# The relative-position attention's loop: the mask of each row's next key moves from one matmul per head, behind the scores, to narrow matmuls ahead of them

## The chip, the cores and the metric

The kernel runs on one core of a Trainium2 chip. The metric is the device time of one execution in microseconds (us). The median of three executions before the change is 651.2 us (650.03 to 652.45).

## The reference

Four layers are applied to x of 8 sequences x 256 tokens x 128 features: a gated linear attention, a mixture of experts, an attention with relative positions, and the mixture of experts again. Only the third, called the second attention here, matters for the change. It has 16 heads of 8 features:

```python
term1 = jnp.einsum('bhqd,bhkd->bhqk', Q, K)
term2 = jnp.einsum('bhqd,kd->bhqk', Q, r)
term3 = jnp.einsum('hd,bhkd->bhk', u, K)[:, :, None, :]
term4 = jnp.einsum('hd,kd->hk', v, r)[None, :, None, :]
scores = (term1 + term3 + _rel_shift(term2 + term4)) / jnp.sqrt(jnp.asarray(dk, dtype=x.dtype))
attn = jax.nn.softmax(scores, axis=-1)
out = jnp.einsum('bhqk,bhkd->bqhd', attn, V).reshape(B, S, H * dv)
```

`_rel_shift` pads a column of zeros and reshapes, so row q takes its positions in one way for keys up to q, in another way for keys from q+2 on, and key q+1 (the row's next key) gets no position term at all.

## The kernel before, in words

The engines are programmed separately (`@block.tensor`, `@block.vector`, `@block.scalar`, `@block.gpsimd`, `@block.sync`) and meet at semaphores. Each engine takes its own instructions in the order written. PE is TensorE, DVE is VectorE, ACT is ScalarE, POOL is GpSimd.

**The units.** The second attention is cut into 64 units. A unit is one sequence, one half of its 128 query rows (`qt` 0 or 1) and a group of four heads (`hg` 0 to 3). Four units make a tile (all 16 heads of 128 rows); tiles of `qt` 0 and of `qt` 1 take turns, so there are 16 tiles in 8 pairs. The loop bodies hold 16 units; every unit k uses the PSUM banks 2(k%2) and 2(k%2)+1 for `main`, the scores of 4 heads x 256 keys, and bank 4 for `other`, the scores of the 128 keys of the diagonal block in the other way of taking positions.

**The next key.** In the diagonal block the scores for keys after the row carry -1e30 on key q+1. It is added by one more matmul into the same PSUM place: `cb[:, 0]` is the identity and `cb[:, 1]` holds -1e30 one right of the diagonal, both 128x128 bf16. For `qt` 0 this place lies in `main` (line 712, four matmuls a unit), for `qt` 1 in `other` (line 734, four a unit). The next key's own term comes in later by itself (`nsd`, `vnext`, `esm`).

**PE's step k** issues, in this order: on every fourth step (k % 4 == 0, from unit 8 on) `turn_out`, four transposes of finished outputs into bank 4 (line 785); `scores` of unit k; `turn` of unit k-2, eight transposes of its exponentials (line 753); `weigh` of unit k-3, their products with the values, in four groups of 32 output rows (line 770, `tile_position=(0, VW * a)`). `scores` runs `other_side` first and `all_keys` second, except on the steps with `turn_out`, where `all_keys` comes first because bank 4 is taken.

**DVE's unit** is: `copy_predicated` of the diagonal block from `other` into `main` (line 1193, the pick, signalled by `s_pick`), the maximum over the keys (line 1196), on every fourth unit the copy of the transposed outputs out of bank 4 (line 1221, after line 785), the negative maximum (line 1200, `s_nmax`), a small subtraction on every fourth unit (line 1232), the copy of the weighted sums (line 1241), and on every fourth unit the denominators (lines 1212 and 1214).

**ACT's unit** is: two copies of the transposed exponentials of unit k-2 (line 1429, `s_col`), then four exponentials of unit k, one per head (line 1422, `s_exp`), and on every fourth unit one small exponential (line 1444).

**The waits that matter.** `other_side` waits until the pick of the unit before has read bank 4. `all_keys` waits, ahead of heads 0 and 2, until the first two and then the last two exponentials of unit k-2 have read the same two banks. Line 1193 waits for the last score matmul of its unit, line 1422 for line 1200.

Of the kernel before, what the change touches and what calls it, by code (L numbers as in the profile page):

```python
# [16 lines left out]
P = 128  # L17
# [3 lines left out]
QT = SEQ // P  # L21
# [20 lines left out]
STK = 2 * HALF  # L42
HG = 4
UPB = QT * (H // HG)
UNITS = BATCH * UPB
BODY = 2 * UPB
VW = 32
# [38 lines left out]
def build_program(nc, x_in, weights, spread_w, consts, rows, positions, row96,  # L86
                  token_ids, clear_row, w1, w2, w3, w1s, w2s, w3s, out, last_phase=4):
    with ExitStack() as ctx:
        def sb(name, shape, dt=F32):
            return ctx.enter_context(nc.sbuf_tensor(name, shape, dt))  # L90

        def signal(name, start=0):
            return Signal(ctx.enter_context(nc.semaphore(name)), start)
# [20 lines left out]
        cb = sb("cb", [P, 4, P], BF16)  # L114
# [65 lines left out]
        kst, qlo, qup = stacks[:, :, 0], stacks[:, :, 1], stacks[:, :, 2]  # L180
# [4 lines left out]
        PS = ctx.enter_context(nc.psum_tensor("PS", [P, 8, 512], F32))  # L185
# [80 lines left out]
        s_scores, s_pick, s_max, s_nmax = signal("s_scores"), signal("s_pick", 1), signal("s_max"), signal("s_nmax")  # L266
        s_exp = signal("s_exp", 8)
# [158 lines left out]
        def _(pe):  # L426
# [67 lines left out]
            for n in range(NT):  # L494
                if n % 4 == 0:
                    pe.wait_ge(a_y.sem, a_y.item(n // 4))
                ins = nc.tensor.transpose(PS[:, n // 4, (n % 4) * P:(n % 4 + 1) * P], yT[:, n * P:(n + 1) * P], ident)
                if n % 4 == 3:
                    ins.then_inc(a_yrow.sem, 1)
            for c in range(NC + 1):  # L500
                if c < NC:
                    turn_tiles(4, c, lambda n: yn[:, n], bank0=4)
                if c > 0:
                    pe.wait_ge(ln_cols[4].sem, ln_cols[4].item(c - 1))
                    for n in range(4 * (c - 1), 4 * c):
                        ins = nc.tensor.matmul(PS[:, n // 4, (n % 4) * P:(n % 4 + 1) * P], ynT[:, n * P:(n + 1) * P],
                                               W[:, W_O:W_O + D], start=True, stop=True)
# [155 lines left out]
            def attention():  # L663
# [3 lines left out]
                for c in range(NC + 1):  # L667

                    for j, w in enumerate((W_BQ, W_BS, W_BK) if c < NC else ()):
                        if c > 0:  # L670
                            pe.wait_ge(b_raw.sem, b_raw.item((c - 1) * 3 + j))
                        nc.tensor.matmul(PS[:, 4 + j], W[:, w:w + P], xT[:, c * CH:(c + 1) * CH],
                                         start=True, stop=True).then_inc(b_proj.sem, 1)
# [6 lines left out]
                    for n in range(4 * c - 4, 4 * c) if c > 0 else ():  # L680
                        for j, (ahead, w) in enumerate(((0, W_BQ), (1, W_BK), (0, W_BV), (1, W_BV))):
                            ins = nc.tensor.matmul(PS[:, j, n % 4 * D:(n % 4 + 1) * D],
                                                   xT[:, n * P + ahead:(n + 1) * P + ahead], W[:, w:w + D],
                                                   start=True, stop=True)
# [7 lines left out]
                def scores(i, k, tile_out):  # L692
                    u = i * BODY + k
                    k = k % BODY
                    par, qt, hg = k // UPB, (k // HG) % QT, k % HG
                    if k % UPB == 0:

                        pe.wait_ge(b_stack[par].sem, i * (16 * N_BATCH) + 16 * (N_CONST + N_BATCH))
                    q = slice(qt * P, (qt + 1) * P)
                    main = PS[:, 2 * (k % 2):2 * (k % 2) + 2].rearrange("p a (b j) -> p (a b) j", b=2)  # L700

                    def all_keys():

                        for a in range(HG):
                            h = HG * hg + a
                            if a % 2 == 0:

                                pe.wait_ge(s_exp.sem, s_exp.spare(u * HG + (a + 1), 2 * HG))
                            if qt == 0:
                                nc.tensor.matmul(main[:, a], qup[0:STK + 1, par, h, q], kst[0:STK + 1, par, h],  # L710
                                                 start=(a % 2 == 0), stop=False, skip_group_check=True)
                                ins = nc.tensor.matmul(main[:, a, 0:P], cb[:, 0], cb[:, 1],
                                                       start=False, stop=True, skip_group_check=True)
                            else:
                                ins = nc.tensor.matmul(main[:, a], qlo[0:STK, par, h, q], kst[0:STK, par, h],
                                                       start=(a % 2 == 0), stop=True, skip_group_check=True)
                        return ins

                    def other_side():

                        pe.wait_ge(s_pick.sem, s_pick.spare(u, 1))
                        if tile_out is not None:

                            pe.wait_ge(s_otc.sem, s_otc.item(tile_out))
                        for a in range(HG):
                            h = HG * hg + a
                            other = PS[:, 4, a * P:(a + 1) * P]
                            if qt == 0:
                                ins = nc.tensor.matmul(other, qlo[0:STK, par, h, q], kst[0:STK, par, h, q],  # L729
                                                       start=(a == 0), stop=True, skip_group_check=True)  # L730
                            else:
                                nc.tensor.matmul(other, qup[0:STK + 1, par, h, q], kst[0:STK + 1, par, h, q],
                                                 start=(a == 0), stop=False, skip_group_check=True)
                                ins = nc.tensor.matmul(other, cb[:, 0], cb[:, 1], start=False, stop=True,
                                                       skip_group_check=True)
                        return ins

                    if tile_out is None:
                        other_side()
                        ins = all_keys()  # L740
                    else:
                        all_keys()
                        ins = other_side()
                    ins.then_inc(s_scores.sem, 1)

                def turn(u, k):
                    k = k % BODY
# [10 lines left out]
                def weigh(i, k):  # L758
                    u = i * BODY + k
                    k = k % BODY  # L760
                    par, hg = k // UPB, k % HG
                    pe.wait_ge(s_col.sem, s_col.item(u * 2 + 1))
                    if k % UPB == 0:

                        pe.wait_ge(b_vring.sem, b_vring.item(i * 2 + par))
                    pe.wait_ge(s_avc.sem, s_avc.spare(u, 1))
                    for j in range(QT):
                        for a in range(HG):
                            h = HG * hg + a
                            ins = nc.tensor.matmul(PS[VW * a:VW * (a + 1), 7, 0:P],  # L770
                                                   vring[:, par, j, h * VW:(h + 1) * VW],
                                                   prT[:, k % 2, a, j * P:(j + 1) * P],
                                                   start=(j == 0), stop=(j == QT - 1), tile_position=(0, VW * a),
                                                   skip_group_check=True)
                    ins.then_inc(s_av.sem, 1)
# [12 lines left out]
                def step(i, k, u_min=None):  # L788

                    u = i * BODY + k  # L790
                    free_run = u_min is None
                    turns = k % HG == 0 and (free_run or u_min >= 8)
                    if turns:
                        turn_out(i, k, u_min)
                    if free_run or u_min < UNITS:
                        tile_out = i * (BODY // HG) + (k - 8) // HG if turns else None
                        if k >= BODY:
                            scores(i + 1, k - BODY, tile_out)
                        else:
                            scores(i, k, tile_out)  # L800
                    if free_run or 2 <= u_min < UNITS + 2:
                        turn(u - 2, k - 2)
                    if free_run or 3 <= u_min < UNITS + 3:
                        weigh(i, k - 3) if k - 3 < BODY else weigh(i + 1, k - 3 - BODY)

                for k in range(5):
                    step(0, k, k)
                with pe.Fori(0, UNITS // BODY - 1) as i:
                    for k in range(5, BODY + 5):
                        step(i, k)  # L810
                last = UNITS // BODY - 1
                for k in range(5, BODY + 5):
                    step(last, k, last * BODY + k)


                for n in range(NT):
                    if n % 4 == 0:
                        pe.wait_ge(t_on.sem, t_on.item(n + 3))
                    ins = nc.tensor.transpose(PS[:, n // 4, (n % 4) * P:(n % 4 + 1) * P], on[:, n], ident)
                    if n % 4 == 3:  # L820
                        ins.then_inc(b_on_turn.sem, 1)
                for n in range(NT):
                    if n % 4 == 0:
                        pe.wait_ge(b_on_col.sem, b_on_col.item(n // 4))
                    ins = nc.tensor.matmul(PS[:, 4 + n // 4, (n % 4) * P:(n % 4 + 1) * P], onT[:, n * P:(n + 1) * P],
                                           W[:, W_BO:W_BO + D], start=True, stop=True)
# [3 lines left out]
            if last_phase >= 3:  # L830
                attention()
# [854 lines left out]
```

## Time and profile before

| what | number |
|---|---|
| median of three executions | 651.2 us |
| the profiled execution | 651.45 us |
| its span | 649.6 us |
| PE, DVE, ACT, POOL busy over the span | 84%, 63%, 52%, 28% |
| the loop of 64 units | about 308 to 495 us of the span |
| granted TensorE clock in the loop, from 350 us on | 1.00 (its 2.4 GHz level) |

The page gives for each engine its busy time over the span; the other views give instructions one by one with start and length in us from the span's start. Matmul ends are modelled, so a matmul's length holds its way through the array, and what one costs in a stream is the distance between starts. In the loop PE, DVE and ACT are all near full, so it has to be read unit by unit.

### The profile page before, as it was taken

The numbers are of one execution on the slowest core, as the hardware profiler recorded it, in microseconds if no ns is written. First come the engines' busy times: TensorE is split into PE (matmuls) and PEld (weight loads), VectorE is DVE, ScalarE is ACT, GpSimd is POOL, SyncE is SP. The second block draws the span as 40 slices with busy tenths as digits, with TensorE's granted clock in tenths as the row PEclk, the third lists the DMA queues.
The fourth block names the chain that finished last, engine by engine and source line by source line (L and its number), as shares of the span: only waits on it lengthen the run. The fifth ranks groups of instructions, "written<-read, shape, count | busy, mean of one in ns | idle before, by whom it ended". The sixth has DMA issues, their size and how long they took to land.

```text
span 649.6 us, 13502 instructions
## 1 busy us (share of the span) xinstructions
PE 548.9 (84%) x4042; PEld 363.6 (56%) x4043; DVE 407.6 (63%) x1022; ACT 341.0 (52%) x734; POOL 180.7 (28%) x232
## 2 busy tenths in 40 slices
PE   2988568979999968364859999999997797999997
PEld 2322163545666545254748878778875354566654
DVE  4799774623333274995749999999995472333323
ACT  6311076223333355753648999999996622233331
POOL 0377600451222303763002121211111035133220
PEclk9999877999999996786789999999999799899999
DMA  8950000022111080249893754685200001211104
GB/s 296 343 99 0 1 1 1 26 57 35 35 36 30 10 159 9 105 154 209 232 137 68 116 81 79 90 120 82 41 3 1 1 21 60 36 34 32 35 10 131
DMA packets 79846, 48.95 MB, mean 75 GB/s; under 512 B 10980, under 2 KB 76066, under 8 KB 79804
## 3 DMA queue, kind: packets, MB, share of 16 engines
q1 hardware_dynamic: 77312, 44.26, 32.4%
q0 software_dynamic: 2496, 4.22, 1.9%
q8 instruction: 19, 0.31, 0.2%
q14 instruction: 19, 0.16, 0.1%
HBM read 32.17 MB, written 17.20 MB: 76 GB/s over the span
## 4 chain that ended last, share of the span: by engine, by line
PE 55%; DVE 17%; issue 8%; ACT 8%; SPq 6%; DMA 4%; POOL 1%; DVEq 0%; ACTq 0%; POOLq 0%
PE PS L610 8%; PE PS L753 7%; PE PS L590 6%; PE PS L595 6%; SPq L292 6%; PE PS L770 4%; PE PS L518 4%; PE PS L602 3%; ACT xn L1296 3%; PE PS L525 3%; DVE PS L899 3%; DVE arena L908 2%; PE PS L710 2%; PE PS L530 2%; DVE stats L853 1%
## 5 line engine op out<-in xcount | busy, mean ns | idle before, releaser
L1422 ACT ACTIVATE arena<-PS,nmax 128x256 f32<-128x256 f32 x256 | 101.3, 488 | 17.1 <-DVE nmax L1200 15.7
L1497 POOL DMA_INDIRECT token_out<-arena,slot_ids x46 | 45.2, 983 | 129.4 <-DVE arena L1055 129.4
L1196 DVE TENSOR_REDUCE mxs<-PS 128x4 f32<-128x1024 f32 x64 | 78.4, 1224 | 2.2
L1429 ACT COPY arena<-PS 128x512 f32<-128x512 f32 x128 | 70.8, 625 | 9.1 <-PE PS L753 9.1
L753 PE MATMUL PS<-C,arena 128*128 128x128 f32 x512 | 70.3, 281 | 1.1 <-ACT arena L1429 0.9
L1356 ACT COPY arena<-PS 128x512 f32<-128x512 f32 x46 | 27.0, 586 | 79.4 <-PE PS L602 79.4
L610 PEld LDWEIGHTS PS<-w3t,arena 128*128 128x128 f32 x368 | 44.5, 191 | 34.4 <-issue 34.4
L1055 DVE COPY arena<-PS 128x128 f32 (+1 forms) x46 | 13.4, 292 | 79.8 <-PE PS L610 79.8
L753 PEld LDWEIGHTS PS<-C,arena 128*128 128x128 f32 x512 | 56.5, 143 | 5.8 <-ACT arena L1422 1.0
L1193 DVE COPY_PREDICATED PS<-msk,PS 128x512 f32<-128x512 uint8 x64 | 44.1, 690 | 19.5 <-PE PS L729 8.9
L610 PE MATMUL PS<-w3t,arena 128*128 x368 | 52.6, 286 | 3.2 <-ACT arena L1356 3.2
L1491 POOL DMA_INDIRECT slot_rows<-xn,slotu x32 | 30.9, 966 | 82.7 <-DVE slotu L1019 73.6
L1482 POOL TENSOR_TENSOR arena<-arena 128x512 f32<-128x512 f32 x32 | 40.4, 1266 | 37.8 <-DVE arena L908 34.1
L590 PE MATMUL PS<-w,arena 128*128 x92 | 49.3, 618 | 0.0
L595 PE MATMUL PS<-w,arena 128*128 x92 | 48.0, 604 | 0.0
L1062 DVE TENSOR_TENSOR arena<-arena,PS 128x512 f32<-128x512 f32 x46 | 31.6, 688 | 25.0 <-PE PS L595 18.8
L1351 ACT ACTIVATE arena<-PS 128x512 f32<-128x512 f32 x46 | 27.5, 597 | 36.8 <-PE PS L590 36.8
L518 PEld LDWEIGHTS PS<-w3t,arena 128*128 128x128 f32 x256 | 33.7, 200 | 21.5 <-DVE arena L948 15.4
L431 PE MATMUL PS<-C,xn 128*128 128x128 f32 x80 | 19.6, 392 | 30.9 <-ACT xn L1296 30.9
L770 PE MATMUL PS<-arena 128*32 128x128 f32 x1024 | 41.4, 279 | 0.5 <-DVE arena L1241 0.5
L1343 ACT ACTIVATE arena<-PS 128x512 f32<-128x512 f32 x32 | 18.6, 597 | 44.2 <-PE PS L525 43.0
L518 PE MATMUL PS<-w3t,arena 128*128 128x128 f32 x256 | 37.1, 291 | 4.9 <-DVE arena L948 4.5
(155 smaller groups left out, 1057.8 us busy)
## 6 DMA issues: line engine op xcount, KB each, us to landing
arena<-query_parts SPq DMA_DIRECT2D x32, 192.0 KB
query_parts<-arena SPq DMA_DIRECT2D x12, 384.0 KB, 3.9
w<-w_dram SPq DMA_DIRECT2D x2, 2048.0 KB, 14.3
arena<-query_parts SPq DMA_DIRECT2D x32, 128.0 KB
arena<-key_parts SPq DMA_DIRECT2D x8, 384.0 KB
slot_rows<-crow SPq DMA_DIRECT2D x2, 1483.5 KB, 12.1
arena<-slot_rows SPq DMA_DIRECT2D x46, 64.5 KB, 1.9
w3t<-w_dram SPq DMA_DIRECT2D x8, 256.0 KB, 6.4
```

The lines of the kernel that those rows point to most:

```text
L518: ins = nc.tensor.matmul(PS[:, 4, t * P:(t + 1) * P], hT[:, k, t * P:(t + 1) * P], w3t[:, NE, k], start=(k == 0 and t == 0), stop=(k == KI ...
L590: nc.tensor.matmul(PS[:, k % 2], xrT[:, k], w12[:, e, 0:INTER], start=True, stop=True).then_inc(e_gate[f].sem, 1)
L595: nc.tensor.matmul(PS[:, 2 + k % 2], xrT[:, k], w12[:, e, INTER:2 * INTER], start=True, stop=True).then_inc(e_up[f].sem, 1)
L610: ins = nc.tensor.matmul(PS[:, 7, 0:P], ehT[:, k % 2, j * P:(j + 1) * P], w3t[:, e, j], start=(j == 0), stop=(j == KI - 1))
L753: ins = nc.tensor.transpose(PS[:, 5 + a // 2, ((a % 2) * QT + j) * P:((a % 2) * QT + j + 1) * P], pr[:, k % 2, a, j * P:(j + 1) * P], ident)
L770: ins = nc.tensor.matmul(PS[VW * a:VW * (a + 1), 7, 0:P], vring[:, par, j, h * VW:(h + 1) * VW], prT[:, k % 2, a, j * P:(j + 1) * P], star ...
L1193: nc.vector.copy_predicated(main[:, :, qt * P:(qt + 1) * P], msk[:, qt], PS[:, 4].rearrange("p (a j) -> p a j", a=HG)).then_inc(s_pick.sem, 1)
L1196: nc.vector.tensor_reduce(mxs[:, k % 2], main, AX_X, ALU.max).then_inc(s_max.sem, 1)
L1422: nc.scalar.activation(pr[:, k % 2, a], main[:, a], ACT.Exp, scale=SCALE, bias=nmax[:, (k // HG) % 2, h:h + 1]).then_inc(s_exp.sem, 1)
L1429: nc.scalar.copy(prT[:, k % 2, 2 * a:2 * a + 2].rearrange("p a t -> p (a t)"), PS[:, 5 + a])\
L1482: nc.gpsimd.tensor_tensor(zb[:, e], qT[:, bass.ts(c, CH)], hb[:, e % 4], ALU.mult)\
L1497: pool.indirect_dma_start(token_out[:, :], bass.IndirectOffsetOnAxis(ap=slot_ids[:, s:s + 1], axis=0), er[:, s], None, bounds_check=TOK - ...
```

## The change

The four (`qt` 0: in `main`; `qt` 1: in `other`) 128x128 mask matmuls behind the scores are gone. A new function `hide_next` writes the mask first, with `start=True`, and the score matmuls then add onto it (`start=False`); where the mask wrote nothing, they overwrite. The mask goes by groups of 32 rows: each matmul takes 32 columns of the identity as weights, writes 32 PSUM rows and only the 33 columns (32 in the last group) in which these rows have their next key, for all heads of one bank at once. For `qt` 0 that is two banks x four groups, with 2 heads x 33 columns each; for `qt` 1 it is one bank x four groups, with 4 heads x 33 columns each.

`hide_next` for unit k+1 is issued at the end of PE's step k, behind `weigh`. For `qt` 0 it waits there until all four exponentials of unit k-1 are done, which have read the same banks; for `qt` 1 until the pick of unit k is done. On `qt` 1 units whose step begins with `turn_out` (7 of 32) it does nothing, since bank 4 is taken, and the old mask matmuls stay. On `qt` 0 units whose step begins with `turn_out` the mask into `main` is issued ahead of `turn_out`.

```diff
                             if qt == 0:
-                                nc.tensor.matmul(main[:, a], qup[0:STK + 1, par, h, q], kst[0:STK + 1, par, h],
-                                                 start=(a % 2 == 0), stop=False, skip_group_check=True)
-                                ins = nc.tensor.matmul(main[:, a, 0:P], cb[:, 0], cb[:, 1],
+                                ins = nc.tensor.matmul(main[:, a], qup[0:STK + 1, par, h, q], kst[0:STK + 1, par, h],
                                                        start=False, stop=True, skip_group_check=True)
...
-                                nc.tensor.matmul(other, qup[0:STK + 1, par, h, q], kst[0:STK + 1, par, h, q],
-                                                 start=(a == 0), stop=False, skip_group_check=True)
-                                ins = nc.tensor.matmul(other, cb[:, 0], cb[:, 1], start=False, stop=True,
-                                                       skip_group_check=True)
+                                last = tile_out is None
+                                ins = nc.tensor.matmul(other, qup[0:STK + 1, par, h, q], kst[0:STK + 1, par, h, q],
+                                                       start=(a == 0 and not last), stop=last, skip_group_check=True)
+                                if not last:
+                                    ins = nc.tensor.matmul(other, cb[:, 0], cb[:, 1], start=False, stop=True,
+                                                           skip_group_check=True)
...
+                def hide_next(i, k, turns):
+
+                    u = i * BODY + k
+                    k = k % BODY
+                    qt = (k // HG) % QT
+                    if qt == 1 and turns:
+                        return
+                    if qt == 0:
+                        pe.wait_ge(s_exp.sem, s_exp.spare(u * HG + HG - 1, 2 * HG))
+                        places = [PS[:, 2 * (k % 2) + b].rearrange("p (a j) -> p a j", a=2) for b in range(2)]
+                    else:
+                        pe.wait_ge(s_pick.sem, s_pick.spare(u, 1))
+                        places = [PS[:, 4].rearrange("p (a j) -> p a j", a=HG)]
+                    for place in places:
+                        heads = place.shape[1]
+                        for g in range(P // VW):
+                            rows = slice(VW * g, VW * (g + 1))
+                            cols = slice(VW * g, min(VW * (g + 1) + 1, P))
+                            wide = cols.stop - cols.start
+                            nc.tensor.matmul(place[rows, :, cols], cb[:, 0, rows],
+                                             cb[:, 1, cols].rearrange("p (a j) -> p a j", a=1).to_broadcast([P, heads, wide]),
+                                             start=True, stop=False, tile_position=(0, VW * g), skip_group_check=True)
...
                         weigh(i, k - 3) if k - 3 < BODY else weigh(i + 1, k - 3 - BODY)
-
+                    if free_run or u_min + 1 < UNITS:
+                        hide_next(*((i, k + 1) if k + 1 < BODY else (i + 1, k + 1 - BODY)),
+                                  (k + 1) % HG == 0 and (free_run or u_min + 1 >= 8))
+
+                hide_next(0, 0, False)
```

## Rows read from the trace of the kernel before

**Rows 1.** The page, part 1: busy us and share of the span, count.

```profile
PE 548.9 (84%) x4042; PEld 363.6 (56%) x4043; DVE 407.6 (63%) x1022; ACT 341.0 (52%) x734; POOL 180.7 (28%) x232
```

**Rows 2.** Busy time in two tiles; columns: stretch, length, PE, PEld, DVE, ACT, POOL, clock, DMA.

```profile
382.85:393.31 10.46, 10.46 (x150) 8.59 (x149) 9.87 (x20) 10.10 (x27) 1.80 (x5) 1.00 1.04 142
393.31:403.92 10.61, 10.61 (x150) 8.45 (x149) 9.99 (x20) 10.11 (x27) 2.31 (x7) 1.00 0.19 38
```

**Rows 3.** Chain that ended last, 382.85 to 425.44 us, shares by line.

```profile
by line: PE PS L753 29.5%; PE PS L770 17.5%; PE PS L710 8.4%; PE PS L729 5.7%; PE PS L785 5.5%; PE PS L715 5.2%; issue 4.4%; PE PS L712 4.3%; PE PS L732 4.2%; DVE PS L1193 3.3%; DVE mxs L1196 2.9%; PE PS L734 2.7%; ACT arena L1422 2.2%; ACT
```

**Rows 4.** Timeline of a qt 0 tile; columns: start us, length us, instruction.

```profile
384.00 0.69 DVE L1193 COPY_PREDICATED PS<-msk,PS 128x512 f32<-128x512 uint8 x1
385.14 0.40 PE L729 MATMUL PS<-arena 96*128 96x128 bf16 x4
385.37 0.27 PE L710 MATMUL PS<-arena 97*128 97x256 bf16 x1
385.48 0.22 PE L712 MATMUL PS<-cb 128*128 128x128 bf16 x1
385.54 0.27 PE L710 MATMUL PS<-arena 97*128 97x256 bf16 x1
...
386.66 0.67 DVE L1193 COPY_PREDICATED PS<-msk,PS 128x512 f32<-128x512 uint8 x1
387.60 0.40 PE L729 MATMUL PS<-arena 96*128 96x128 bf16 x4
388.90 1.57 ACT L1422 ACTIVATE arena<-PS,nmax 128x256 f32<-128x256 f32 x4
388.91 0.69 DVE L1193 COPY_PREDICATED PS<-msk,PS 128x512 f32<-128x512 uint8 x1
...
391.29 1.62 ACT L1422 ACTIVATE arena<-PS,nmax 128x256 f32<-128x256 f32 x4
391.35 0.69 DVE L1193 COPY_PREDICATED PS<-msk,PS 128x512 f32<-128x512 uint8 x1
```

**Rows 5.** Timeline, from a qt 0 tile into a qt 1 tile.

```profile
393.34 0.31 DVE L1221 COPY arena<-PS 128x144 f32<-128x144 f32 x1
394.12 0.28 DVE L1241 TENSOR_SCALAR arena<-PS 128x128 f32<-128x128 f32 x1
394.60 0.70 DVE L1193 COPY_PREDICATED PS<-msk,PS 128x512 f32<-128x512 uint8 x1 [0.20 <-PE PS L734]
```

**Rows 6.** Timeline, from a qt 1 tile into a qt 0 tile.

```profile
401.20 0.60 PE L715 MATMUL PS<-arena 96*128 96x256 bf16 x4
...
401.90 1.62 ACT L1422 ACTIVATE arena<-PS,nmax 128x256 f32<-128x256 f32 x4
401.95 0.70 DVE L1193 COPY_PREDICATED PS<-msk,PS 128x512 f32<-128x512 uint8 x1
403.26 0.66 PE L785 MATMUL PS<-C,arena 128*128 128x128 f32 x4
403.75 0.27 PE L710 MATMUL PS<-arena 97*128 97x256 bf16 x1
403.95 0.31 DVE L1221 COPY arena<-PS 128x144 f32<-128x144 f32 x1
404.45 1.57 ACT L1422 ACTIVATE arena<-PS,nmax 128x256 f32<-128x256 f32 x4
405.07 0.70 DVE L1193 COPY_PREDICATED PS<-msk,PS 128x512 f32<-128x512 uint8 x1
```

**Rows 7.** PE behind a pick, at a turn of the loop.

```profile
376.18 0.70 DVE L1193 COPY_PREDICATED PS<-msk,PS 128x512 f32<-128x512 uint8 x1 [0.36 <-issue]
376.92 0.10 PEld L732 LDWEIGHTS PS<-arena 97*128 97x128 bf16 x1 [0.46 <-DVE PS L1193]
```

**Rows 8.** Line 770 alone in short stretches; columns: stretch, length, PE busy (matmuls under way), clock, DMA.

```profile
387.00:387.05 0.05, 0.03 (x4) 1.00 1.04 143
...
387.15:387.20 0.05, 0.05 (x8) 1.00 1.08 133
```

## The prediction

> **What bounds the kernel now.** I read the page first: PE is busy 84% of the span [rows 1], which says little, as the loop is one stage of several. So I took the busy time tile by tile: in a tile of 10.46 us and one of 10.61 us PE is covered all the time, but DVE stands at 9.87 and 9.99 us and ACT at about 10.1 [rows 2]. Three engines lie within 6% of one another; PE is the longest, and the chain that ended last runs through it almost alone, the two mask lines 712 and 734 with 4.3% and 2.7% [rows 3]. With covers this thin the shares decide nothing. I read the timeline: when each pick starts, what it waits for, and where the fourth exponential of a unit ends, since that is what the new wait is for.
>
> In the qt 0 tile the picks start at 384.00, 386.66, 388.91 and 391.35 [rows 4]: distances 2.66, 2.25 and 2.44. The 2.66 holds the denominators and the 2.25 is DVE back to back, so these two are DVE's floors; the 2.44 is 0.19 above its floor, by PE. From the fourth pick of a tile to the first of the next it is 3.25 into qt 1 [rows 4, 5] and 3.12 into qt 0 [rows 6]. DVE's floor there is about 2.97: the copy of line 1241 ends at 394.40, the next pick can start 0.08 ahead of that, which is 0.98 behind line 1221 at 393.34 [rows 5], and line 1221 comes 1.99 behind its pick [rows 4, 5]. Fourth pick to fourth pick, a qt 0 tile takes 3.12 + 2.66 + 2.25 + 2.44 = 10.47, a qt 1 tile 10.60 (391.35 to 401.95), a pair 21.07. DVE's floor is 10.13 for each. So at most 0.8 us a pair can be won however fast PE gets, 8 pairs: 6.5 us.
>
> **The change part by part.**
>
> *Removed.* A mask matmul costs the distance to the next start, 0.06 (385.48 to 385.54) [rows 4]: four make 0.23 us a unit.
>
> *Added.* No such narrow matmul with bf16 stands in the trace. The nearest are line 770's, 128 rows x 32 columns in the same four groups: four start inside 0.03 us, the next four about 0.13 later [rows 8], so four groups run side by side. Those are f32 with 128 columns. Below: a 128-column bf16 matmul is 0.06, 66 columns half of it, two rounds 0.06. Above: two rounds at 0.13, 0.26. I take 0.12 for qt 0 (an estimate: two rounds, each with 0.03 of stream and as much again for its weights; it lies nearer the lower end, as bf16 streams at half the price of the f32 round and the four start together) and 0.09 for qt 1 (one round of 132 columns; bounds 0.06 and 0.13). PE's own work so falls by 0.11 a unit in qt 0 and by 0.14 on three of four units in qt 1.
>
> *Moved: the wait.* For qt 1 the wait is that of the old `other_side`, at the same place in PE's order: nothing. For qt 0 it isn't. `all_keys` used to wait for the last two exponentials of unit k-2 only ahead of its third head, 0.57 us behind the place where the mask now stands (0.23 for line 729, 0.34 for two heads with masks) [rows 4]. At the end of a qt 1 tile PE comes to that place at 403.26, and the exponentials end at 401.90 + 1.62 = 403.52 [rows 6]. So PE will stand, and behind it in its queue stand `turn_out`, all scores, the transposes and the weighted sums. A wait is seen about 0.04 late (pick ends 376.88, PE starts 376.92) [rows 7].
>
> *What is late next.* I follow a pair with t = 0 at the fourth pick of a qt 1 tile (401.95). Terms: pick to end of that unit's exponentials 3.81 (386.66 to 388.90 + 1.57), for a third unit 4.0, where ACT itself is full [rows 4]; for a fourth 4.07 [rows 6]. Mask place to pick: mask 0.12, line 729 0.23, three keys 0.11 each, and 0.42 from the start of the last key matmul (401.20 + 0.33) to the pick [rows 4, 6]: 1.11. PE from mask place to mask place: 2.46 (385.14 to 387.60) less 0.23 plus 0.12: 2.35.
> - First unit of qt 0: exponentials of the tile before end at 1.70 (they end at 1.57 now; 0.13 later, as the qt 1 tile's fourth pick gets closer to its third). Mask place 1.74, `turn_out` starts 1.86 instead of 1.31 and ends 0.66 later at 2.52. Line 1221 starts today 0.03 behind the end of `turn_out` (403.95) [rows 6], so it has no cover: it moves to 2.55, and the pick to 2.55 + 0.98 = 3.53 (now 3.12).
> - Second unit: DVE's floor, 3.53 + 2.66 = 6.19. PE reaches its mask place at 4.6 and the wait ends at 4.7, both early enough.
> - Third: exponentials of the first end at 7.34, mask place 7.38 (PE arrives 7.0), pick 8.49.
> - Fourth: exponentials of the second end at 10.00, mask place 10.04 (PE arrives 9.7), pick 11.15. Now 10.47: **+0.68** for the qt 0 tile.
> - The qt 1 tile: PE is at `turn_out` at 10.04 + 2.35 = 12.39; then 0.49 to the keys [rows 6], 0.43 for them, 0.41 to the last mask, 0.48 to the pick as at 394.60: 14.20, which is 3.05 behind the fourth pick. Then DVE's floors 2.66, 2.25, 2.25, which PE now makes: 10.21 against 10.60, **-0.39**.
>
> A pair: +0.29, 8 pairs +2.3 us. Against the profiled execution's 651.45 that is 653.8; the median shown is 0.25 below it, so 653.6 as the prediction. Nothing outside the loop changes: the one call of `hide_next` ahead of it stands in front of PE's wait for the stacks.
>
> The size hangs on the mask's cost, which lies on this path twice, and on where the wait ends. With 0.06 for the mask the pair is +0.17 (+1.4 us), with 0.26 it is +0.57 (+4.6 us); each tenth of a microsecond by which the exponentials are seen earlier or later moves it by 0.2 a pair, 1.6 us.
>
> **The rivals.**
>
> *B. The narrow matmuls don't run side by side*, and each costs what a full one does, 0.06: eight make 0.46, four 0.23, so nothing is saved in qt 1 and qt 0 pays twice 0.34 more on the path above. The tile becomes 11.15 + 0.68 = 11.83, qt 1 stays at 10.60, the pair is +1.36, 662. Halfway it is 658. For it: bf16 in this shape isn't in the trace. Against: line 770 [rows 8]. The Trainium skill bears on this (TensorE: Matmul & The Clock Gate, Part 3, "The mechanism"): a weight load overlaps running matmuls only where their row groups differ, and all of these take all 128 rows. By it and the page's 27 ns for 32 columns of weights, eight would cost 8 x (0.027 + 0.0275) = 0.44 us, an estimate; line 770's four starts inside 0.03 us with the same rows speak against it.
>
> *C. Faster: the wait finds its exponentials done.* Then PE keeps its gain everywhere and the tiles go to DVE's floor, 10.13 and 10.21: the pair is -0.73, 645.6 us. It decides at one point: whether PE sees the fourth exponential when it reaches the mask place. Today it would miss it by 0.26 [rows 6], and a shorter PE step comes there sooner still, so I need an ACT that gets 0.3 us ahead, which its 10.1 of 10.5 us [rows 2] hardly allows. For it speaks that PE is the engine on the chain [rows 3].
>
> *D. No change: the wait takes what the masks give.* With the exponentials seen 0.1 earlier and the mask at 0.06 the pair is -0.03 and the time 651 (650 to 652).
>
> **How the numbers follow.** The forecast has 0.45 (652 to 656), B 0.17 (656.5 to 662), C 0.17 (645 to 648), D 0.21. What a measurement of this kernel can tell from no change is about 0.5%, 3.3 us: below 647.9 or above 654.5. All of C is faster: 0.17. B and 0.18 of the forecast (a mask of 0.2 or more, or a later wait) are slower: 0.35. The rest, 0.48, is the same. The range 647.5 to 659 holds D, the forecast, half of B and the edge of C, some 0.8. The likeliest case alone: 652 to 656.
>
> **What the profile after would show.** Right: the first narrow matmuls of qt 0 wait for line 1422, on most units, 0.1 to 0.5 us each; line 1221 waits for line 785 once in each pair; qt 0 tiles near 11.1 us and qt 1 tiles near 10.2; narrow matmuls starting in fours. Wrong: starts 0.06 apart one by one (B); no wait for line 1422 and both tiles near 10.2 (C). The forecast also fails if ACT, with its slack of 0.3 us a tile, moves where exponentials end by more than the tenth that I allow, for then every place of the working shifts.

## The result, and the profile after

The median over 20 executions is 654.83 us (650.51 to 657.42) against 651.23 before (646.93 to 652.45, also 20); the ratio is 1.006 with a 95% interval of 1.0044 to 1.0077, so the change makes the kernel 0.6% slower, about 3.9 us by the ratio. The forecast was 653.6 us.

The profiled execution took 652.77 us with a span of 650.5, only 0.9 above the span before. That understates the loss: the ninth unit waits for the second sequence's transfers, and its pick started at 338.36 us in this profile and at 340.51 in the one before. Over all eleven profiles of this study that pick starts anywhere from 335.5 to 343.1 us. Two more stretches outside the steady loop vary: from the ninth to the twelfth pick 8.2 to 9.4 us (8.23 before, 9.17 after), from the 64th pick to the end 160.6 to 162.7 (162.69 before, 161.00 after). In between, a place of the loop repeats within a profile to a few hundredths of a microsecond, so I measure a kernel's loop from the twelfth pick to the 64th: 138.20 us before, 142.01 after, **+3.81**. Each kernel has one profile, so how far this distance varies between executions of one kernel is not shown.

The page's first part, busy time by engine, as in [rows 1]:

```profile
PE 547.3 (84%) x4170; PEld 357.0 (55%) x4171; DVE 407.5 (63%) x1022; ACT 341.7 (53%) x734; POOL 180.9 (28%) x232
```

PE is busy 1.6 us less and the kernel is slower. By stretches from fourth pick to fourth pick (columns as in [rows 2]; qt 0, qt 1, qt 0, qt 1, the last with the turn of the loop):

```profile
380.32:391.58 11.26, 10.53 (x167) 8.18 (x166) 9.92 (x22) 10.53 (x27) 1.81 (x5) 1.00 0.93 129
391.58:401.95 10.37, 10.29 (x149) 7.86 (x148) 9.86 (x21) 9.64 (x25) 2.31 (x7) 1.00 0.37 49
401.95:413.34 11.39, 10.65 (x167) 8.29 (x167) 10.03 (x22) 10.64 (x28) 1.81 (x5) 1.00 0.90 130
413.34:424.27 10.93, 10.51 (x150) 8.00 (x149) 10.03 (x20) 9.75 (x26) 2.33 (x7) 1.00 0.30 44
```

The same four took 10.50, 10.60, 10.48 and 11.01 before. The qt 0 tiles lost 0.76 and 0.91, the qt 1 tiles won 0.23 and 0.08. The turn of the loop is the place, once in 16 units, where DVE starts its loop body anew and where, in the tiles shown here, a pick comes 3.10 us behind the last one. In the qt 0 tiles PE now has 0.7 us in which it does nothing; in both tiles of [rows 2] it was covered throughout.

The timeline of the qt 0 tile shows where. The lines have moved: 727 is the old 729, 776 the old 753, 793 the old 770, 808 `turn_out`, 1220 the pick, 1248 the copy out of bank 4, 1449 the exponentials; 765 is the new mask.

```profile
380.31 1.62 ACT L1449 ACTIVATE arena<-PS,nmax 128x256 f32<-128x256 f32 x4
380.32 0.69 DVE L1220 COPY_PREDICATED PS<-msk,PS 128x512 f32<-128x512 uint8 x1
381.09 0.64 PE L793 MATMUL PS<-arena 128*32 128x128 f32 x16
381.98 0.24 PE L765 MATMUL PS<-cb 128*32 128x66 bf16 x8 [0.24 <-ACT arena L1449]
382.18 0.65 PE L808 MATMUL PS<-C,arena 128*128 128x128 f32 x4
382.87 0.31 DVE L1248 COPY arena<-PS 128x144 f32<-128x144 f32 x1 [0.60 <-PE PS L808]
383.88 0.69 DVE L1220 COPY_PREDICATED PS<-msk,PS 128x512 f32<-128x512 uint8 x1
...
384.99 0.24 PE L765 MATMUL PS<-cb 128*32 128x66 bf16 x8
385.17 0.40 PE L727 MATMUL PS<-arena 96*128 96x128 bf16 x4
386.15 1.57 ACT L1449 ACTIVATE arena<-PS,nmax 128x256 f32<-128x256 f32 x4 [0.25 <-DVE nmax L1227]
386.54 0.67 DVE L1220 COPY_PREDICATED PS<-msk,PS 128x512 f32<-128x512 uint8 x1
386.81 0.64 PE L793 MATMUL PS<-arena 128*32 128x128 f32 x16
387.77 0.24 PE L765 MATMUL PS<-cb 128*32 128x66 bf16 x8 [0.32 <-ACT arena L1449]
387.95 0.40 PE L727 MATMUL PS<-arena 96*128 96x128 bf16 x4
388.94 0.69 DVE L1220 COPY_PREDICATED PS<-msk,PS 128x512 f32<-128x512 uint8 x1
390.41 0.25 PE L765 MATMUL PS<-cb 128*32 128x66 bf16 x8 [0.17 <-ACT arena L1449]
391.58 0.69 DVE L1220 COPY_PREDICATED PS<-msk,PS 128x512 f32<-128x512 uint8 x1 [0.27 <-PE PS L710]
```

Read it from the top. The exponentials of the tile before end at 380.31 + 1.62 = 381.93; the mask ahead of `turn_out` starts 0.05 later, `turn_out` behind it, and DVE's copy out of bank 4, which had no slack in [rows 6], stands 0.60 us for it. The first pick comes 3.56 us behind the fourth of the tile before (3.15 at the same place before). Then 387.77 and 390.41: twice more PE waits for line 1449 with the whole next score step behind it, and the third and fourth pick come after 2.40 and 2.64 where [rows 4] have 2.25 and 2.44. The last row names its releaser: DVE waits for the score matmuls of line 710.

### The profile page after: what moved, and what is told of

Its sections match the earlier page's. It is cut to its first block, busy times and chain, and to the rows that moved or that the text cites. A ratio compares the mean times of both kernels' runs of the same rounds, so it can differ in the third digit from the quotient of the medians.

```text
span 650.5 us, 13761 instructions
## 1 busy us (share of the span) xinstructions
PE 547.3 (84%) x4170; PEld 357.0 (55%) x4171; DVE 407.5 (63%) x1022; ACT 341.7 (53%) x734; POOL 180.9 (28%) x232
## 4 chain that ended last, share of the span: by engine, by line
PE 46%; DVE 19%; ACT 13%; issue 11%; SPq 5%; DMA 4%; POOL 0%; DVEq 0%; ACTq 0%; POOLq 0%
PE PS L610 8%; PE PS L590 6%; PE PS L595 6%; SPq L292 5%; ACT arena L1449 4%; PE PS L518 4%; PE PS L776 4%; PE PS L602 3%; ACT xn L1323 3%; DVE PS L926 3%; PE PS L525 3%; DVE arena L935 2%; DVE mxs L1223 2%; ACT arena L1456 2%; PE PS L530 2%
## 5 line engine op out<-in xcount | busy, mean ns | idle before, releaser
L1223 DVE TENSOR_REDUCE mxs<-PS 128x4 f32<-128x1024 f32 x64 | 78.4, 1224 | 2.2
L776 PEld LDWEIGHTS PS<-C,arena 128*128 128x128 f32 x512 | 58.6, 145 | 7.6 <-ACT arena L1456 3.3
```

What stands on the lines that cost most here:

```text
L776: ins = nc.tensor.transpose(PS[:, 5 + a // 2, ((a % 2) * QT + j) * P:((a % 2) * QT + j + 1) * P], pr[:, k % 2, a, j * P:(j + 1) * P], ident)
L1223: nc.vector.tensor_reduce(mxs[:, k % 2], main, AX_X, ALU.max).then_inc(s_max.sem, 1)
```

## The experiments

All kernels of the table compute the reference; the two at the end of this section do not, as said there. Each ratio is to executions of the kernel before that ran with it. The base's median was 650.1 to 650.9 us in these groups. "Loop" is the distance from the twelfth to the 64th pick in the profile.

| kernel | ratio to before, 95% interval | loop, us | against before |
|---|---|---|---|
| before | 1 | 138.20 | |
| after the change | 1.006 (1.0044 to 1.0077) | 142.01 | +3.81 |
| wait_only | 1.0092 (1.0059 to 1.0124) | 142.76 | +4.56 |
| wide_ahead | 1.0085 (1.0052 to 1.0118) | 142.29 | +4.09 |
| behind_turn_out | 1.0045 (1.0024 to 1.0065) | 139.66 | +1.46 |
| behind_other | 1.0003 (0.9976 to 1.003) | 138.54 | +0.34 |
| qt1_only | 1.0014 (0.9992 to 1.0036) | 137.98 | -0.22 |
| half_ahead | 0.9997 (0.9975 to 1.0019) | 137.68 | -0.52 |
| narrow_in_place | 1.0096 (1.0065 to 1.0127) | 143.25 | +5.05 |

The theory: the loss is the early wait for all four exponentials on qt 0, and the narrow matmuls themselves are cheap. The rival: the narrow matmuls cost more than they save.

**wait_only**, the kernel before with nothing added but the wait:

```diff
                         weigh(i, k - 3) if k - 3 < BODY else weigh(i + 1, k - 3 - BODY)
+                    if free_run or u_min + 1 < UNITS:
+                        if ((k + 1) % BODY // HG) % QT == 0:
+                            pe.wait_ge(s_exp.sem, s_exp.spare((u + 1) * HG + HG - 1, 2 * HG))
```

> The kernel before with the wait of the qt 0 masks alone, at the end of the step, and all masks where they were. Theory: the wait alone makes the first pick of a qt 0 tile 0.4 us later and lengthens the third and fourth, qt 0 tiles of about 11.2, qt 1 tiles of 10.6: 655 to 658. Rival (narrow matmuls): 651, as no narrow matmul is left.

655.8 us. Timeline of a qt 0 tile of this kernel (line 785 is `turn_out`, 1224 the copy out of bank 4, 1196 the pick):

```profile
386.08 0.65 PE L785 MATMUL PS<-C,arena 128*128 128x128 f32 x4 [0.41 <-ACT arena L1425]
386.77 0.31 DVE L1224 COPY arena<-PS 128x144 f32<-128x144 f32 x1 [0.57 <-PE PS L785]
387.89 0.70 DVE L1196 COPY_PREDICATED PS<-msk,PS 128x512 f32<-128x512 uint8 x1
390.55 0.67 DVE L1196 COPY_PREDICATED PS<-msk,PS 128x512 f32<-128x512 uint8 x1
391.86 0.39 PE L729 MATMUL PS<-arena 96*128 96x128 bf16 x4 [0.30 <-ACT arena L1425]
393.09 0.70 DVE L1196 COPY_PREDICATED PS<-msk,PS 128x512 f32<-128x512 uint8 x1 [0.20 <-PE PS L712]
395.72 0.70 DVE L1196 COPY_PREDICATED PS<-msk,PS 128x512 f32<-128x512 uint8 x1 [0.26 <-PE PS L712]
```

The same three stalls without one narrow matmul, picks 2.66, 2.54 and 2.63 apart, and a loop 0.75 us longer than after the change. That is the whole loss and more: the narrow masks give a little back, 0.57 of the 0.75 us in the qt 1 tiles, whose masks stay wide here. The rival falls.

**wide_ahead**, places and waits of the change with full masks:

```diff
-                        for g in range(P // VW):
...
+                        nc.tensor.matmul(place[:, :, 0:P], cb[:, 0],
+                                         cb[:, 1].rearrange("p (a j) -> p a j", a=1).to_broadcast([P, heads, P]),
+                                         start=True, stop=False, skip_group_check=True)
```

> The masks at the new places and with the new waits, but as full 128x128 matmuls, one for a bank. Theory: the place costs, not the shape; qt 0 as in the changed kernel plus 0.1 a pair, qt 1 loses most of its gain: 655 to 657. Rival (narrow matmuls cost more than they save): faster than the changed kernel, 653 or less.

655.42 us; the loop is 0.28 us longer than with narrow masks (0.04 a pair). Not as I expected, none of that lies on qt 0: its six tiles take 67.80 us with full masks and 67.97 with narrow ones. The seven qt 1 tiles take 74.49 and 74.03 (74.90 before), so there the shape is about half of the gain. So at these places the shape has no part in the loss.

**behind_turn_out**, on steps with `turn_out` the qt 0 mask and its wait moved behind it:

```diff
                         turn_out(i, k, u_min)
+                        if (k % BODY // HG) % QT == 0 and (free_run or u_min < UNITS):
+                            hide_next(*((i, k) if k < BODY else (i + 1, k - BODY)), False)
...
```

> The changed kernel, but on steps with turn_out the qt 0 mask and its wait stand behind turn_out. Theory: line 785's transposes are on time again for the copy out of bank 4, the first pick of a qt 0 tile comes 3.1 us behind the one before it in place of 3.6, so about 0.45 us less a pair: 651 to 652. Rival (narrow matmuls): no change against the changed kernel, 654.8.

652.23 us, just above the 651 to 652 expected; of the loop's 3.81 us, 2.35 are gone. Timeline (1222 is the pick, 1250 the copy out of bank 4):

```profile
378.38 0.66 PE L808 MATMUL PS<-C,arena 128*128 128x128 f32 x4
378.97 0.25 PE L765 MATMUL PS<-cb 128*32 128x66 bf16 x8
379.08 0.31 DVE L1250 COPY arena<-PS 128x144 f32<-128x144 f32 x1
380.23 0.70 DVE L1222 COPY_PREDICATED PS<-msk,PS 128x512 f32<-128x512 uint8 x1
...
384.12 0.24 PE L765 MATMUL PS<-cb 128*32 128x66 bf16 x8 [0.41 <-ACT arena L1451]
...
386.75 0.24 PE L765 MATMUL PS<-cb 128*32 128x66 bf16 x8 [0.17 <-ACT arena L1451]
```

The copy out of bank 4 starts 0.04 behind the end of line 808 with no idle time marked, and the first pick comes after 3.18, and 3.30 in the other pair (3.15 and 3.12 before the change). By the loop of this one profile, one mask in four with its wait, moved past four transposes, carried about six tenths of the loss. The times alone don't separate this kernel from the changed one: the intervals of 1.0045 and 1.006 overlap. The two later stalls are untouched.

**behind_other**, the qt 0 mask right ahead of `all_keys` on every step:

```diff
                         other_side()
+                        if qt == 0:
+                            hide_next(i, k, False)
                         ins = all_keys()
...
```

> The changed kernel, but the qt 0 mask and its wait for all four exponentials stand right ahead of all_keys, so behind line 727 and behind turn_out. Theory: the copy out of bank 4 is on time again and line 727 runs under the wait, which takes 0.2 us off the way from the exponentials to the third and fourth pick; two more changes of the tile shape cost some 0.1 us a unit; qt 0 tiles of 10.6 to 10.8, 650.5 to 652. Rival (narrow matmuls): as the changed kernel, 654.8, or worse by the changes of shape.

651.74 us, no difference from the kernel before. Picks 3.19, 2.65, 2.26 and 2.55, a qt 0 tile of 10.65 (10.77 in the other pair); the third pick is on DVE's floor again. Two parts cancel here: the six qt 0 tiles still take 1.27 us more than before the change, the seven qt 1 tiles 0.94 less.

**qt1_only**, old masks on qt 0:

```diff
-                    if qt == 1 and turns:
+                    if qt == 0 or turns:
                         return
...
```

> Only the qt 1 units take the narrow masks ahead; the qt 0 units keep the wide masks behind their scores and the old waits. Theory (the loss is the early wait on qt 0): qt 0 tiles return to about 10.5 us, qt 1 tiles stay near 10.4, the time is 648.5 to 650.5, below the kernel before. Rival (the narrow matmuls cost more than they save): qt 1 tiles of 10.6 or more and no gain, 651 or more.

651.03 us: the qt 0 loss is gone, but the gain that I expected isn't there, and here the forecast of the theory misses. The fourth pick of a qt 1 tile comes after 2.28 in place of 2.42, yet the first pick of the next tile after 3.26 in place of 3.12. The views name it: PE's transposes of that step (line 778) wait for ACT's copies (line 1458), and the copy out of bank 4 (line 1250) for `turn_out`, which stands behind them (weight loads of PE, then DVE):

```profile
402.62 0.90 PEld L778 LDWEIGHTS PS<-C,arena 128*128 128x128 f32 x8 [0.27 <-ACT arena L1458]
404.96 0.31 DVE L1250 COPY arena<-PS 128x144 f32<-128x144 f32 x1 [0.20 <-PE PS L810]
```

**half_ahead**, on qt 0 only the first bank ahead, behind the first two exponentials:

```diff
-                        pe.wait_ge(s_exp.sem, s_exp.spare(u * HG + HG - 1, 2 * HG))
-                        places = [PS[:, 2 * (k % 2) + b].rearrange("p (a j) -> p a j", a=2) for b in range(2)]
+                        pe.wait_ge(s_exp.sem, s_exp.spare(u * HG + 1, 2 * HG))
+                        places = [PS[:, 2 * (k % 2) + b].rearrange("p (a j) -> p a j", a=2) for b in range(1)]
...
```

> On qt 0 only the first bank's mask (heads 0 and 1) is narrow and ahead, and it waits for the first two exponentials alone; heads 2 and 3 keep the wide masks behind their scores and the old wait. Theory: the first two exponentials end 0.7 us earlier, PE doesn't stand, qt 0 tiles return to about 10.5 us: 650 to 651.5. Rival (narrow matmuls): half of the loss stays, 653.

650.9 us, the same as before the change; the loop is the shortest of the exact ones, by 0.52 us or 0.4%, which the times can't confirm. No PE wait for the exponentials is among the longest ones any more. Heads 2 and 3 keep their wide masks and the old wait. That the wait for two exponentials costs nothing and that for four costs 0.6% is the theory's sharpest test.

**narrow_in_place**, on qt 0 narrow masks inside `all_keys`, ahead of each two heads, with the old waits:

```diff
                             if qt == 0:
+                                if a % 2 == 0:
+                                    half = main[:, a:a + 2]
+                                    for g in range(P // VW):
...
```

> On qt 0 the narrow masks stand inside all_keys, four ahead of heads 0 and 1 and four ahead of heads 2 and 3, with the old waits, so no wait is early but the tile shape changes four times more a unit. Theory (the wait is the loss): only the changes of shape cost, some 0.25 us a unit, 652 to 657, and no long wait for line 1422. Rival (narrow matmuls side by side are cheap and nothing else counts): 651 or less.

657.12 us, the slowest of all and just above the 652 to 657 expected, without an early wait. Timeline of one score step (716 the mask, 719 the keys, 736 the old 729):

```profile
387.52 0.40 PE L736 MATMUL PS<-arena 96*128 96x128 bf16 x4
387.84 0.21 PE L716 MATMUL PS<-cb 128*32 128x66 bf16 x4
387.99 0.39 PE L719 MATMUL PS<-arena 97*128 97x256 bf16 x2
388.31 0.21 PE L716 MATMUL PS<-cb 128*32 128x66 bf16 x4
388.46 0.39 PE L719 MATMUL PS<-arena 97*128 97x256 bf16 x2
```

Two heads take 0.47 us (387.84 to 388.31) where [rows 4] have 0.34 with the wide masks: going into the four groups and out again costs 0.13 more than two wide masks do. What this costs depends on how often it happens: behind_other has all eight in one go, and there its line 727, the eight masks and the way back take 0.51 (386.44 to 386.95) where line 729 and four wide masks took 0.46. Beside line 793, which works in the same groups, the eight take 0.18, but all eight at that place need the early wait for four exponentials.

**before_short_copies and qt1_short_copies** ask who takes the gain of qt 1. In both, ACT copies only half the columns, so that part of the attention isn't computed; the second has the qt 1 masks ahead.

```diff
-                        nc.scalar.copy(prT[:, k % 2, 2 * a:2 * a + 2].rearrange("p a t -> p (a t)"), PS[:, 5 + a])\
+                        nc.scalar.copy(prT[:, k % 2, 2 * a:2 * a + 1].rearrange("p a t -> p (a t)"), PS[:, 5 + a, 0:QT * P])\
...
```

> The kernel before with ACT's copies of the transposed exponentials at half width (heads 1 and 3 of each unit are left out of the copy, their place holds ones, so part of the attention's output is not computed). It takes some 0.5 us a unit off ACT and is the base for the next run. With ACT out of the way PE and DVE pace the loop: tiles of 10.2 to 10.5 us.

> The qt 1 masks alone ahead, with the same half-width copies, part of the output left out in the same way. Theory (what PE saves on qt 1 is given back one unit later, where PE waits for ACT's copies): with the copies short the saving holds, a pair of tiles is 0.2 to 0.4 us shorter than in the run before, 1.5 to 3 us in all. Rival (the saving is worth nothing, as DVE is full anyway): both runs alike, pairs equal to 0.05 us.

648.75 and 647.93 us; ratios to the kernel before 0.998 (0.9958 to 1.0002) and 0.9947 (0.9923 to 0.9971), intervals that overlap. The loops are 136.15 and 135.81 us. With ACT out of the way the next tile's first pick no longer gives the gain back (2.88 and 2.89 in the one pair, 3.03 and 3.01 in the other), so ACT did take it. But a pair without the turn of the loop is only 0.08 shorter (10.17 + 10.46 against 10.18 + 10.37), not 0.2 to 0.4, and one with it 0.03. With short copies the fourth pick of a qt 1 tile came after 2.36 even with the old masks, 0.09 above the 2.27 that it falls to, so little was left to win. Neither expectation holds whole; ACT takes the gain, and behind ACT stands DVE.

## Why the prediction was right, and where it was off

**What bounds the loop.** Held in part: three engines lie within a few per cent, and PE's 1.6 us less of busy time brought nothing. But the sum still let the qt 1 tiles win by PE's shorter steps, and that is where it failed (below).

**The moved wait and what it makes late.** The mechanism held. With t = 0 at the fourth pick (380.32): mask ahead of `turn_out` forecast at 1.74, measured 1.66; copy out of bank 4 2.55 and 2.55; first pick 3.53 and 3.56; second 6.19 and 6.22; third mask 7.38 and 7.45, third pick 8.49 and 8.62; fourth mask 10.04 and 10.09, fourth pick 11.15 and 11.26. That the first terms fit so closely is partly luck: in this pair the exponentials ended at 1.61, 0.09 earlier than the 1.70 taken, and hid that the mask took longer. In the pair that the forecast followed (t = 0 at 401.95, in this profile too), they end at 1.72:

```profile
403.71 0.24 PE L765 MATMUL PS<-cb 128*32 128x66 bf16 x8 [0.24 <-ACT arena L1449]
403.94 0.65 PE L808 MATMUL PS<-C,arena 128*128 128x128 f32 x4
404.62 0.31 DVE L1248 COPY arena<-PS 128x144 f32<-128x144 f32 x1 [0.73 <-PE PS L808]
405.64 0.70 DVE L1220 COPY_PREDICATED PS<-msk,PS 128x512 f32<-128x512 uint8 x1
```

The mask starts at 1.76, `turn_out` 0.23 behind it, the first pick stands at 3.69 in place of 3.53, and the tile takes 11.39 in place of 11.15. wait_only and half_ahead show that the wait is the cause, behind_turn_out which part of it weighs most.

**The mask's cost**, the term "I take 0.12 for qt 0", was too low: 384.99 to 385.17 and 387.77 to 387.95 are 0.18, and ahead of `turn_out` it is 0.20 (381.98 to 382.18) and 0.23. In wide_ahead two full masks at these places take 0.23 (389.34 to 389.57), as much as the four old ones behind the scores, so the narrow shape saves 0.05 a unit or less here where the sum had 0.11. The eight do run side by side, as rival B denied: alone in short stretches (columns as in [rows 8]) five are under way by 385.03 and all eight by 385.08.

```profile
384.98:385.03 0.05, 0.04 (x5) 1.00 0.99 102
385.03:385.08 0.05, 0.05 (x8) 1.00 1.10 113
```

What I left out is the 0.09 until the first full matmul starts. For qt 1 the same: 0.17 instead of 0.09 (395.77 to 395.94), though part of this was paid before as well: from line 770's first matmul to the first of `other_side` it took 0.58 (395.15 to 395.73), now 0.63 (395.31 to 395.94). The Trainium skill (TensorE: Matmul & The Clock Gate, Part 3, "The mechanism") has weight loads overlap only where the row groups differ; here they are the same, and eight matmuls with their loads start inside 0.1 us, so the measurement decides against reading it that way for groups of columns.

**The gain of qt 1**, "-0.39" a tile, was the step that failed: 0.23, and 0.08 in tiles with the turn of the loop. The first pick stood at 3.17, not 3.05, as the sum gave PE "0.43 for them", the keys, and then went on at once. The scores of `other` behind the keys wait until DVE has copied bank 4. After the change (line 713 the keys, 731 the scores of `other`):

```profile
393.29 0.60 PE L713 MATMUL PS<-arena 96*128 96x256 bf16 x4
393.86 0.10 PEld L731 LDWEIGHTS PS<-arena 97*128 97x128 bf16 x1 [0.24 <-DVE arena L1248]
394.75 0.70 DVE L1220 COPY_PREDICATED PS<-msk,PS 128x512 f32<-128x512 uint8 x1 [0.20 <-PE PS L734]
```

And before it:

```profile
393.14 0.60 PE L715 MATMUL PS<-arena 96*128 96x256 bf16 x4
393.70 0.10 PEld L732 LDWEIGHTS PS<-arena 97*128 97x128 bf16 x1 [0.24 <-DVE arena L1221]
```

Both times it is some 0.57 us from the keys to these scores: the wait stood in the trace before, and the sum left it out. And I took "8 pairs" as alike: in every second one DVE comes late out of its loop (3.10 for a floor of 2.66, before and after alike), and there three of the four picks come as before. A pair cost 0.53 without that turn (11.26 + 10.37 against 10.50 + 10.60) and 0.83 with it (11.39 + 10.93 against 10.48 + 11.01), where the sum had 0.29. From the twelfth pick to the 64th, with six qt 0 and seven qt 1 tiles, the sum's terms give +4.1 and -2.7; measured are +4.66 and -0.87. So three quarters of the miss are the gain of qt 1, the rest is qt 0. In the time, +2.3 us became +3.9, inside the 652 to 656 of the forecast's case but over the 0.5% line that I had thought more likely not crossed (0.48 against 0.35). The range of 647.5 to 659 also held no change at all, so the rows and wait_only speak for the mechanism, and the time alone does not.

**The rivals.** B is excluded as a mechanism, though narrow_in_place shows what it had not named, the price of going in and out of the groups. C's point of decision was named rightly: half_ahead, where PE finds its exponentials done (with one bank's mask ahead), loses nothing. But even then the loop falls by 0.52 us and not by C's 5.8: ACT and DVE keep the rest. D's time, 651, is that of qt1_only and half_ahead, not of the change.

**Open.** Whether the qt 0 masks could gain if ACT and DVE had room was not tried; the half-width copies were run only with the qt 1 masks.

## What to carry to other kernels

Where an engine takes its instructions in order, work moved earlier takes its wait along, and the wait then holds everything that used to run under it: before moving, write down when the wait ends, when the engine gets there, and what stands behind it, above all what another engine copies without slack. Where three engines are full within a few per cent, a shorter one of them can gain nothing until the next has been shortened too. Waiting only for the part that is needed (two exponentials instead of four) made the move free here.

## What the runs showed of the hardware that was not expected

- Matmuls with 128x32 weights in four groups of columns start eight inside 0.1 us, but the next full matmul comes 0.18 us after the first of them. Ahead of two full matmuls and behind others, as in narrow_in_place, four of them cost 0.24 us (0.47 less 0.23 for the two heads), more than two wide masks (0.11). The Trainium skill (TensorEngine Tiling (Array Packing), "Key Properties") says that a change of the tiling mode drains the array; the 0.13 us that these cost over two wide masks agrees with it, though no row shows the drain itself.
- A semaphore of ACT let PE start 0.05 us after the recorded end of the exponential (381.93 to 381.98, 387.72 to 387.77).
- Two profiles of kernels that differ by 0.6% differed by 0.2%, as the transfers ahead of the ninth unit end several microseconds earlier or later from one profile to the next. The stretch of the loop behind them gave +3.81 us, close to the 3.9 of the 20 executions.
